# A decoder layer with five instruction lists: late-needed weights loaded by SyncE's list, and the step order written anew

## The edit

The transfers of the value weights, of the ternary and Hadamard weights, and of the output weights with the biases of value and output become three steps of SyncE's list (`load_wv`, `load_ffn`, `load_wo`), which stand behind the first `load_ctx`. The value weights get a semaphore of their own, which the first `v` step awaits; `x_plus_bo` and `copy_ot` await the other three transfers. All five lists are written anew; each still holds the same steps apart from the three added. The diff, with the long lists cut to their beginnings:

```diff
               ("pool", "w1_low"), ("pool", "w2_low"))
 
+FFN_STEPS = (("sp", "load_wv"), ("sp", "load_ffn"), ("sp", "load_wo"), ("act", "ffn_abs"), ("pe", "ffn_sum"),
+             ("dve", "ffn_ternary"))
+
 
 ORDER = {
...
     "pe": """
-        k*2 q*2 scores ffn_sum v scores k v w_sum*2 q scores k turn_probs*2 w_sum scores attend turn_probs v
-        turn_probs w_sum attend k turn_probs scores v turn_probs w_sum attend k turn_probs scores v turn_probs
-        attend w_sum turn_o out_proj w_sum q k turn_x1 turn_probs scores turn_probs L1*2 q L1*2 w_sum scores L1
-        L2*3 v L1 L2 L1*2 turn_probs L1 turn_probs attend L2 turn_probs L2 turn_probs L2 L1 scores k L2 L1
...
+        k q*2 k scores v scores k w_sum v turn_probs ffn_sum scores w_sum q turn_probs v w_sum k scores
+        turn_probs w_sum turn_probs k scores v turn_probs attend scores w_sum v turn_probs k turn_probs attend
+        turn_probs attend w_sum attend turn_o scores out_proj turn_probs v turn_probs q k turn_probs scores
+        w_sum turn_x1 turn_probs attend L1 q L1*4 w_sum k L2 scores turn_probs L2 turn_probs attend L1*2 v L1
+        turn_probs attend turn_probs scores L2*4 L1*2 L2*2 L1*2 L2*2 L1 L2 attend turn_probs L1*2 turn_o L2
...
     "dve": """
-        ffn_ternary first_max select*4 w_scale first_max select*3 w_scale keep select*7 keep first_max w_scale
-        select*2 normalise select*2 first_max select*2 normalise w_scale select keep select*6 w_scale normalise
-        select keep first_max gate_sums first_max normalise w_scale gate_sums select*3 ln1_stats select*4 keep
-        w_scale select*2 x1t_low select first_max select*4 keep select w_scale first_max gate_scale select*6
...
+        gate_sums first_max gate_sums select first_max select w_scale select*5 keep select*2 ffn_ternary w_scale
+        select*5 first_max keep select*2 w_scale select*5 first_max keep select*2 w_scale select*5 first_max
+        keep select normalise w_scale select*4 first_max select normalise select normalise w_scale normalise
+        keep select*2 first_max ln1_stats select*5 keep select*2 w_scale x1t_low first_max normalise select*5
...
     "act": """
-        copy_k*2 copy_q*2 ffn_abs copy_scores copy_v w1_squares copy_k w2_squares copy_scores copy_v w1_high
-        w2_high w1_squares w2_squares exp w1_high w2_high copy_q copy_scores w1_squares exp copy_probs
...
+        copy_k copy_q*2 copy_k copy_scores copy_v w1_squares copy_scores w2_squares exp w1_high w2_high copy_k
+        ffn_abs w1_squares w2_squares copy_scores exp w1_high copy_v copy_probs w2_high w1_squares copy_q
...
     "pool": """
-        spread_q*4 w1_low w2_low x_plus_bo w1_low w2_low spread_q*4 w1_low w2_low w1_low w2_low w1_low w2_low
-        w1_low w2_low rstd1 spread_q x_plus_bo spread_q w1_low spread_q h_low*2 w2_low h_low*2 spread_q w1_low
...
+        spread_q*4 w1_low w2_low x_plus_bo w1_low w2_low spread_q*3 w2_low spread_q w1_low w2_low w1_low w2_low
+        w1_low w2_low x_plus_bo rstd1 spread_q*2 w1_low spread_q*2 w1_low h_low w2_low h_low*2 w1_low spread_q
...
     "sp": """
-        load_xa load_xt load_w*2 load_x load_ctx load_xt move_v load_xa load_w load_x load_xt load_w load_xa
-        load_w load_xa load_w load_xa load_w move_v load_ctx load_w load_xt load_x load_xt load_xa load_ctx
-        move_v load_xa load_x move_v load_ctx load_x load_xt store load_ctx load_xt move_v load_x load_ctx store
-        move_v load_x load_xt store load_ctx move_v load_x store move_v load_ctx store*5
+        load_ctx load_wv load_xt load_xa load_w load_ffn load_wo load_x load_w load_xt move_v load_ctx load_xa
+        load_w load_x load_xt load_w load_xa load_w load_xa load_w load_xa load_w move_v load_x load_xt load_xa
+        load_w load_xt load_xa load_ctx move_v load_x load_ctx load_xt move_v load_x store load_ctx move_v
+        load_x load_xt load_ctx load_xt store move_v load_x store load_ctx move_v load_x store move_v load_ctx
+        store*5
     """,
 }
 
@@ -272,7 +275,7 @@
     for e in range(EXPERTS):
         for engine, name in PREP_STEPS:
             yield engine, name, 0, e
-    for engine, name in (("act", "ffn_abs"), ("pe", "ffn_sum"), ("dve", "ffn_ternary")):
+    for engine, name in FFN_STEPS:
         yield engine, name, 0
 
 
@@ -400,7 +403,7 @@
         ps_o = [bank("ps_o0"), bank("ps_o1")]
 
 
-        s_const, s_vo, s_ffnw = sem("s_const"), sem("s_vo"), sem("s_ffnw")
+        s_const, s_wv, s_vo, s_ffnw = sem("s_const"), sem("s_wv"), sem("s_vo"), sem("s_ffnw")
         k_loaded, q_loaded = ([sem(f"{n}_loaded{g}") for g in range(GROUPS)] for n in "kq")
         w1_loaded = [sem(f"w1_loaded{i}") for i in range(STAGED)]
         w2_loaded = [sem(f"w2_loaded{i}") for i in range(STAGED)]
@@ -521,6 +524,15 @@
                         sp.wait_ge(pool_const, 1)
                     sp.dma_start(v_pad[0:64, 0, :, :], v_sb[0:64, v % RING, :, :]).then_inc(s_pad, 16)
                     sp.dma_start(v_pad[64:P, 1, :, :], v_sb[0:64, v % RING, :, :]).then_inc(s_pad, 16)
+                elif name == "load_wv":
+                    sp.dma_start(wv_sb[:, :, :], rows(wvt)).then_inc(s_wv, 16)
+                elif name == "load_ffn":
+                    sp.dma_start(ffn_sb[:, :, :], rows(ffnt)).then_inc(s_ffnw, 16)
+                    sp.dma_start(had_sb[:, :, :], rows(c_hadamard)).then_inc(s_ffnw, 16)
+                elif name == "load_wo":
+                    sp.dma_start(wo_sb[:, :, :], rows(wot)).then_inc(s_vo, 16)
+                    sp.dma_start(bv_sb[:, :], bv[:, :]).then_inc(s_vo, 16)
+                    sp.dma_start(bo_sb[:, :], bo.rearrange("(a n) -> a n", a=1).broadcast_to([P, D])).then_inc(s_vo, 16)
                 elif name == "load_w":
                     e, = args
                     wait(sp, w1_low_ready, e - STAGED + 1)
@@ -541,12 +553,6 @@
                 sp.dma_start(wq_sb[:, :, cols], rows(wqt)[:, :, cols]).then_inc(q_loaded[g], 16)
             for dst, src in ((bq_sb, bq), (bk_sb, bk), (head_mask, c_heads), (causal, c_causal), (ident, c_ident)):
                 sp.dma_start(dst[:, :], src[:, :]).then_inc(s_const, 16)
-            sp.dma_start(wv_sb[:, :, :], rows(wvt)).then_inc(s_vo, 16)
-            sp.dma_start(ffn_sb[:, :, :], rows(ffnt)).then_inc(s_ffnw, 16)
-            sp.dma_start(had_sb[:, :, :], rows(c_hadamard)).then_inc(s_ffnw, 16)
-            sp.dma_start(wo_sb[:, :, :], rows(wot)).then_inc(s_vo, 16)
-            sp.dma_start(bv_sb[:, :], bv[:, :]).then_inc(s_vo, 16)
-            sp.dma_start(bo_sb[:, :], bo.rearrange("(a n) -> a n", a=1).broadcast_to([P, D])).then_inc(s_vo, 16)
             sp.sem_inc(s_store, 16)
             walk("sp", step, sp)
             sp.wait_ge(s_store, 16 * (len(OUTS) + 1))
@@ -577,7 +583,7 @@
                 elif name == "x_plus_bo":
                     pool.wait_ge(s_x, 16 * (v + 1))
                     if v == 0:
-                        pool.wait_ge(s_vo, 64)
+                        pool.wait_ge(s_vo, 48)
                     wait(pool, t1_ready, v)
                     for b in range(UB):
                         last = nc.gpsimd.tensor_tensor(xb_sb[:, b, :], x_sb[:, b, :], bo_sb[:, :], ALU.add)
@@ -716,7 +722,7 @@
                 elif name == "copy_ot":
                     act.wait_ge(ot_ready, v + 1)
                     if v == 0:
-                        act.wait_ge(s_vo, 64)
+                        act.wait_ge(s_vo, 48)
                     for c in range(CD):
                         for r in range(2):
                             last = act.activation(
@@ -846,7 +852,7 @@
                     project(wk_sb, wait_for_x(v), k_ready, args or range(GROUPS), first_bank("k", *args) if v == 0 else ps_misc)
                 elif name == "v":
                     if v == 0:
-                        pe.wait_ge(s_vo, 64)
+                        pe.wait_ge(s_wv, 16)
                     rows_by([wait_for_x(v)], wv_sb, v_ready)
                 elif name == "ffn_sum":
 
```

More of the change, by code:

```diff
@@ new lines @@
+        turn_probs attend turn_probs scores L2*4 L1*2 L2*2 L1*2 L2*2 L1 L2 attend turn_probs L1*2 turn_o L2
+        scores out_proj L1 turn_probs L2*2 turn_probs scores L2 turn_x1 L2 turn_probs L1*2 attend L1*2 L2 L1 L2
+        L1 L2 L1 turn_x2 L1 L2*2 hadamard L1 turn_probs scores turn_probs L2*3 L1*2 turn_q4 L1 L2 q scores L1
+        attend turn_probs L2 attend turn_probs L2 attend L1 turn_o L2 turn_probs scores out_proj L1 k L1 L2
+        turn_probs L2 turn_x1 L2 scores v L1 turn_probs L1*2 ffn L1 L2*3 L1 attend L1 scores turn_probs L2 L1
@@ new lines @@
+        L2*2 turn_probs L1 attend L1 turn_probs scores L1 L2*3 attend L1 L2*2 turn_x2 L1*2 scores turn_probs L1
+        turn_probs L2 L1 turn_probs attend L1 turn_probs turn_o L2*2 turn_probs L2 out_proj scores L2 q L2
+        turn_probs turn_x1 scores turn_probs L1 attend L1 turn_probs hadamard L1*3 L2*4 L1*2 attend L1 L2 attend
+        L1 turn_q4 L2 ffn L2*2 L1 scores turn_x2 turn_probs L1 turn_probs q L1*2 hadamard L2 scores L2
```

(113 more changed lines are left out.)

19 lines of the change are left out of this document (removed).

## The computation

```python
# x [16,128,256]; attention over each sequence of 128, 16 heads of 16
def _attn(x, Wq, bq, Wk, bk, Wv, bv, Wo, bo):
    q, k, v = (heads(x @ W.T + b) for W, b in ((Wq, bq), (Wk, bk), (Wv, bv)))
    scores = where(causal, -inf, q @ k.T / 4)
    vals, idx = top_k(scores, 32)                 # only the 32 largest of a row stay
    attn = softmax(put(full(-inf), idx, vals))
    return (attn @ v) @ Wo.T + bo
def _xattn(x, weights, ensembles, proj_in, proj_out):      # 8 experts, 256 -> 512 -> 256
    h = relu(einsum('edi,bsi->bsed', proj_in, x))
    o = einsum('eid,bsed->bsei', proj_out, h)
    gate = einsum('bks,bkse->bse', weights, one_hot(ensembles, 8))
    return einsum('bsei,bse->bsi', o, gate)
def _ffn(x, weight):
    xq = quantise_4_bit(x @ Hadamard256)
    wq = ternary(weight)                  # -1, 0, 1 by the mean of |w| of a row
    return xq @ wq.T
x = layernorm(x + _attn(x, ...))
x = layernorm(x + _xattn(x, ctx_512, itok, proj_in, proj_out))
x = layernorm(x + _ffn(x, weight))
```

## Where the time went without the edit

| | before |
|---|---|
| time, median of 3 (lowest to highest) | 563.75 us (563.1 to 564.33) |
| the profiled execution's own time | 563.69 us |
| its span in the trace | 561.9 us |
| mean granted TensorE clock | 0.965 |
| TensorE matmul busy | 516.9 us (92%) |
| VectorE busy | 461.1 us (82%) |
| ScalarE busy | 409.2 us (73%) |
| GpSimd busy | 346.8 us (62%) |

### Its profile

The page is one execution under the profiler, slowest core; times in us unless marked ns, Lnnn a source line. Parts: engine busy times, 40 slices in busy tenths (PEclk is TensorE's granted clock), DMA queues, the critical chain, the costliest instruction groups (busy, mean ns, idle before and its releaser), DMA issues. The chain is left out here.

```text
span 561.9 us, 22317 instructions
## 1 busy us (share of the span) xinstructions
PE 516.9 (92%) x8116; PEld 443.7 (79%) x8116; DVE 461.1 (82%) x2846; ACT 409.2 (73%) x1018; POOL 346.8 (62%) x355
## 2 busy tenths in 40 slices
PE   6577668999999999999999999999999999999973
PEld 5455547888888888888888888888888888888861
DVE  2998999998899999989989999999998989133115
ACT  3788959867877687877768787787796797476631
POOL 2396666963765476457637666747676585477771
PEclk9877979999999999999999999999999999999995
DMA  6652451001000110020000200010001000000000
GB/s 205 207 190 95 147 168 48 22 21 41 22 3 3 42 41 2 25 58 20 5 21 20 55 9 3 21 42 22 3 22 41 2 21 2 3 1 20 3 19 19
DMA packets 23773, 24.08 MB, mean 43 GB/s; under 512 B 2160, under 2 KB 20592, under 8 KB 23664
## 3 DMA queue, kind: packets, MB, share of 16 engines
q1 hardware_dynamic: 23664, 22.65, 13.1%
HBM read 18.32 MB, written 2.10 MB: 36 GB/s over the span
## 5 line engine op out<-in xcount | busy, mean ns | idle before, releaser
L590 POOL TENSOR_TENSOR h_lo<-h_raw,h_hi 128x512 f16<-128x512 f32 x128 | 148.4, 1164 | 101.0 <-ACT h_raw L748 100.3
L955 PE MATMUL ps_o<-w_hi,h_lo 128*128 128x256 f16 x512 | 139.8, 273 | 0.3 <-POOL h_lo L590 0.2
L939 PE MATMUL ps_z<-x1t_hi,w_lo 128*128 128x256 f16 x512 | 139.8, 273 | 0.1
L939 PE MATMUL ps_z<-x1t_lo,w_hi 128*128 128x256 f16 x512 | 139.6, 273 | 0.0
L939 PE MATMUL ps_z<-x1t_hi,w_hi 128*128 128x256 f16 x512 | 139.6, 273 | 0.0
L955 PE MATMUL ps_o<-w_hi,h_hi 128*128 128x256 f16 x512 | 139.6, 273 | 0.0
L955 PE MATMUL ps_o<-w_lo,h_hi 128*128 128x256 f16 x512 | 139.6, 273 | 0.0
L744 ACT ACTIVATE h_hi<-ps_z 128x512 f16<-128x512 f32 x128 | 76.0, 594 | 63.1 <-PE ps_z L939 62.5
L1047 DVE MATCH_REPLACE8 taken<-next,taken 128x64 f32<-128x64 f32 (+4 forms) x480 | 110.6, 242 | 0.1
L611 POOL TENSOR_TENSOR acc<-go_sb,acc 128x512 f32<-128x512 f32 x55 | 70.0, 1273 | 38.6 <-ACT go_sb L758 38.1
L1042 DVE MAX8 next<-taken 128x8 f32<-128x64 f32 (+4 forms) x480 | 85.4, 244 | 0.0
(11 more groups left out here) (149 smaller groups left out, 1024.9 us busy)
## 6 DMA issues: line engine op xcount, KB each, us to landing
w_raw<-in_w1t SPq DMA_DIRECT2D x8, 512.0 KB, 4.7
w_raw<-in_w2t SPq DMA_DIRECT2D x8, 512.0 KB, 5.5
v_pad<-v_sb SPq DMA_DIRECT2D x16, 136.0 KB
xt_sb<-in_xt SPq DMA_DIRECT2D x8, 256.0 KB, 3.5
x_sb<-in_x SPq DMA_DIRECT2D x8, 256.0 KB, 2.9
xa_sb<-in_xt SPq DMA_DIRECT2D x7, 256.0 KB, 3.3
out<-out_sb SPq DMA_DIRECT2D x7, 256.0 KB, 2.1
ctx_sb<-in_ctx_w SPq DMA_DIRECT2D x8, 128.0 KB, 2.2
```

The costliest lines, as they stand in the source:

```text
L590: nc.gpsimd.tensor_tensor(h_lo[:, e % 2, 2 * z:2 * z + 2, :], h_raw[:, z, :, :], h_hi[:, e % 2, 2 * z:2 * z + 2, :], ALU.subtract)\
L939: last = pe.matmul(ps_z[z][:, d * UT:(d + 1) * UT], w[:, e, c, at:at + P], x[:, c, :], start=n == 0, stop=n == len(terms) - 1)
L955: last = pe.matmul(ps_o[e % 2][:, b * D:(b + 1) * D], h[:, e % 2, c, b * SEQ:(b + 1) * SEQ], w[:, e, c, :], start=n == 0, stop=n == len(te ...
```

## Forecast, written ahead of the run

VectorE's first-unit attention was taken to bound the time before the first expert matmul, full TensorE the stretch behind it. First expert input 3 us later minus 5 us of TensorE work gives -2 us: 561.9 us, range 557 to 567.

## On the chip

About level: a run takes 0.42% less time than it did.

| | before | after |
|---|---|---|
| median time | 564.12 us (561.6 to 567.42, 20 runs) | 561.59 us (560.25 to 563.53, 20 runs) |
| the profiled execution's own time | 563.69 us | 563.42 us |
| its span | 561.9 us | 561.6 us |
| its mean granted clock | 0.965 | 0.962 |

The changed kernel takes 0.9958 of the time before, 95% interval 0.9939 to 0.9976. The two profiled executions differ by only 0.3 us. That is a first hint: of the kernel before, an execution near its median was profiled, and of the changed one nearly its slowest, with the lowest clock of its 20 runs.

The account below looks back on a forecast made before the run.

Parts of the forecast that it names:

- from 88.6 us on TensorE is full, and only work taken out counts: From 88.6 to 530 us: TensorE busy 439.6 of 441.4 us at full clock; list order shortens it only by removing work.
- about 5 us of TensorE's work leave the full stretch: Before the first expert matmul: one more score step, value projection, attend and two transposes done, about 5 us gained.
- VectorE reaches the first expert input about 3 us later: Before the first expert matmul: extra selection less gate sums moved early, between 2 us earlier and 6 us later, say 3 later.
- one more tile of selection: VectorE ahead of the first expert input: seven selection steps, one set of maxima, one keep; about 9.5 us with other parts.
- the 16 gate operations: VectorE's gate sums, 8.2 us: about half fit into its first wait of 9.1 us, so 3.5 to 7 us leave the crowded stretch.
- bind the front alone: Before 88.6 us: VectorE, busy 69.4 of 75.1 us, was said to own the first unit's attention; TensorE busy only 49.2.
- the clock of 0.84 in the front: TensorE's clock before 88.6 us, stated while it is busy 49.2 of 75.1 us; no change of it was counted.
- The sum of -2 us: Whole kernel: first expert input 3 us later minus about 5 us of TensorE work leaving the full stretch.
- a badly placed weight transfer as a way to a slower kernel: Strongest way to the other side: new weight order starves a step, besides 6 us extra selection or list collisions; 566.5 us, slower 0.32.

## Afterwards

### Why the prediction was right, and where its sizes were off

**What made the kernel faster.** The time is the start of the first expert matmul plus a nearly fixed rest. The rest is 473.0 to 473.3 us in three traces of the old order (the kernel before, one with its gate sums early, one with 33 matmuls added that nothing reads) and 470.2 to 470.7 us in four of the new one (two of the changed kernel, one with its gate sums late, one with its transfers in the old order; 471.2 in a fifth, with 36 unread matmuls added). These 2.6 us are the gain: the new order does 147 matmuls of attention, 4.2 us of TensorE's work, ahead of that start, where TensorE has idle time (58.0 of 88.6 us busy before). With the medians of the spans, 561.7 and 559.85 us, the start itself moved from about 88.4 to about 89.2 us, 0.8 us later. Sum: -1.8 us between the medians of all 45 and 32 executions (-2.5 us between those of the first 20 each).

**Why the start moved so little although more work stands ahead of it.** VectorE, which prepares the experts' first input, had idle time to fill. In the profiled executions it was busy 7.9 us longer ahead of that start (80.3 against 72.4 us), but its idle time fell by 5.6 us (16.2 to 10.6), of which 4.5 us in its first wait (9.1 to 4.6). With the gate sums, and with them the loading of the next gate inputs, put back late the changed kernel took 564.03 instead of 561.6 us, so computing them in that first wait is worth 2.4 us. TensorE's clock goes the same way: the median changed execution has 32.4 us at half clock, the median one before 43.8. At 0.27 us of time per us at half clock, the slope over 77 executions, that is 3.1 us. These two overlap and are not to be added: with the gate sums late the median was 36.0 us at half clock. By the same line the changed kernel would be 0.7 us slower at equal time at half clock (standard error 0.3). That is a relation between executions and not an experiment: it doesn't show that the gain is the clock's. What shows that the clock can move the time is the kernel before with 33 unread matmuls added to its front: 562.04 instead of 563.53 us, with 22.4 instead of 43.8 us at half clock. The line alone would give 5.8 us for that, so it either overstates the clock or the added matmuls cost the difference. Why the clock is better in the new front stays open. Its share of TensorE time is no larger: 58.3 of 88.5 us in one execution of the changed kernel, 58.0 of 88.6 before.

**Step: from 88.6 us on TensorE is full, and only work taken out counts.** Right. TensorE is busy 439.6 of 441.4 us from 88.6 to 530 us of the kernel before. Two executions of the changed kernel, 2.5 us apart, differed by 2.4 us ahead of the first expert matmul and by 0.1 us behind it.

**Step: about 5 us of TensorE's work leave the full stretch.** The mechanism was right, the size too large: 4.2 us left, and 1.6 us came back as new idle time, mainly two waits of 1.4 and 1.3 us for VectorE's low part of x1 and for a copy of q that now met TensorE's list. Net 2.6 us.

**Step: VectorE reaches the first expert input about 3 us later.** Off by size: the first expert matmul starts 0.8 us later in the medians, 2.3 us in the profiled executions. The prediction set about 9.5 us for one more tile of selection against 3.5 to 7 us for the 16 gate operations. In the profiles the extra tile took about 11 us, more than that (7.9 us more busy time in spite of 3.1 us less for the gate operations). On the other side stand 3.1 us, since the gate operations cost 5.1 instead of 8.2 us when they ran early: before, part of their time was spent behind GpSimd's weight operations (2.21 us for one of 0.27). The first wait shrank by 4.5 us, and VectorE's other idle time by 1.1. And VectorE did not bind the front alone, as the prediction had it: with the old order and only the gate sums early, its 8 us came back as waits of 3.6, 2.8 and 2.6 us for other engines, and the kernel got slower (567.02 against 563.35 us, ratio 1.0039).

**What the prediction left out.** It treated the clock of 0.84 in the front as given. Two executions of the changed kernel, with clocks of 0.85 and 0.90 there, started the experts 2.4 us apart. The sum of -2 us came out near the measured one (-1.8 us in the medians of all executions) because two terms were too large in opposite directions: 3 us where 0.8 was measured and 5 where 2.6 was. That part is luck.

**The transfers.** The prediction said only that the gate inputs are loaded first, and had a badly placed weight transfer as a way to a slower kernel. The order of the transfers was the largest sensitivity found: with the new lists and the transfers in the old order the kernel took 571.23 instead of 561.70 us, and VectorE's first wait, for the gate inputs, was 15.1 instead of 4.6 us. The change itself keeps them first, so it doesn't pay this.

### What to carry to other kernels

Cut the time at the point where the bounding engine becomes full, and compare the part behind it between kernels: here it repeats within 1 us for one order, while the whole time of the kernel before scatters by 6. Where an engine list has a filled and an unfilled stretch, work moved into the unfilled one counts, but only as far as no new wait appears. A list of one engine changed alone can gain nothing: here its gain turned into waits for the lists left as they were. And before two traces are compared, look at where their granted clocks stand among those of many executions.

### What the runs showed of the hardware

- The mean granted clock differs from execution to execution of one kernel (0.955 to 0.968 in 45 executions), and the time goes with it, 0.27 us per us at half clock. In the first 88.5 to 91 us of the changed kernel it was 0.85 in one execution and 0.90 in another.
- The profile's granted clock of 1.00 in the first 7 to 10 us is not what the matmuls show. In the kernel before, 128x256 products in 32 bits took 634 ns up to about 10 us and 379 ns after it; in the changed kernel they fell to 379 ns at about 7.4 us, with nearly the same work ahead. 634 ns is also what such products took from 74.5 to 78 us of the kernel before, where the recorded clock is 0.50. So the clock was most likely at its lower level, 1.2 GHz, in those first us. The Trainium skill's page "TensorE: Matmul & The Clock Gate" (section "Part 1: The HAM clock gate") says that the default state is the throttled one and activity releases it, and that the number of slow matmuls at a kernel's start varies between runs. The traces agree: of the changed kernel's first products seven took 634 ns or more in one execution and eight in the other.
- Matmuls that nothing reads shortened one kernel (ratio 0.9975, 0.9958 to 0.9992), and the same rule lengthened another order of it (1.0073, 1.0045 to 1.0102).
